# Layer 1 attention per block of tiles, an FFN product by seven block products, rows turned by DMAs, logit products on GpSimd

## The chip, the cores and the metric

The kernel runs on the 8 cores of one Trainium2 chip. The batch has 8 sequences and each core computes one of them, with the same program and no traffic between cores. The time is that of the slowest core, in microseconds of the device.

## The reference

Per sequence x is [2048, 1024]. Two layers follow one another, and both have the form x + attention(norm(x)) + ffn(norm(x)).

```
layer 0:  n = layernorm(x)
  q, k, v = n Wq^T, n Wk^T, n Wv^T;  decay = sigmoid(n Wd^T + bd)
  A[t,s] = (q_t . k_s)/32 * exp(log(decay_s + 1e-8) * (s - t - 1))   for s > t, else 0
  attn = (A v) Wo^T * out_scale
  ffn  = n w4(kernel) + bias + (n a) b          w4: round to 4 bits by the largest |w| / 7
layer 1:  n = layernorm(x)
  reads[t] = sum over s < t of gamma^(..t-s..) (n_t . n_(s-1)) (n_s W_write^T)
  attn = n + alpha * reads W_read^T
  ffn  = relu(n q(W1)^T + b1) q(W2)^T + b2       q(W): -1, 0 or 1 by the mean of |W|
```

Layer 0 looks forward (s > t) and layer 1 back (s < t). The second FFN product of layer 1 has an inner size of 4096.

## The kernel before

Everything is bf16 in the products with f32 sums; the ternary weights of layer 1 are fp8. Weights are multiplied with each other first (Wv with Wo, Wq with Wk, W_write with W_read), which saves projections. Rows come in 16 tiles `c` of 128; four tiles make a block `j` of 512. `group` (L211) emits the matmuls of one PSUM bank, eight banks in a ring. Each engine has a queue written in program order (`Queue`, L35), and every instruction waits on tokens of others; so the order of the code is the order on each engine. `Chan` (L70) is a DMA with its own semaphore. DMAs that change the type are issued by GpSimd (`pool`), others by SyncE (`sp`).

1. Wv and WoT are loaded, and their product made (L336 to L356). x tiles come by `x_load`; `ln0_a` makes statistics, `ln0_b` the normalised tile in one of two buffers `xna` and its logit product with Wd on VectorE (L378); `ln0_c` turns it by eight TensorE transposes with the identity (`ln_turn`, L295) and copies it into XN (`ln_land`, L313). `vproj` then projects the tile into V (L421). Wq and Wk come in beside it.
2. The product of Wq and Wk (L469), the 4-bit rounding of kern (L449), `gproj(0)` with the LoRA products between (`lora`, L495).
3. For each block j: `scores0(j)` (L593) over all later tiles, `gproj(j+1)`, and `out0(c)` (L644) for four tiles: FFN and attention of layer 0 in one PSUM sum, then the normalisation of layer 1, the residual tile with b2 added on GpSimd (L683), stored in `res_d`; `turn1` transposes the row for layer 1. `stat_unit` (L541) sums |W1| and |W2| over 32 loads of 1 MB on ScalarE. Near the end Ww and WrT are loaded (L817).
4. The product of Ww and WrT (L827), all 16 projections of layer 1 into V (L841), and 40 of the 64 units of `quant` (L748), each two VectorE operations on a 512 KB load (L731, L737).
5. For each block j: `scores1(j)` (L847), 32 groups of `ffn1` (L872), and `out1(c)` (L892), which for each half of the columns sums c + 1 attention matmuls and 32 FFN matmuls in one bank. VectorE adds the residual and SyncE stores the tile.

Of the kernel before, what the change touches and what calls it, by code (L numbers as in the profile page):

```python
# [82 lines left out]


def build_nc():
# [24 lines left out]
    ident_in = din("ident", [128, 128], BF16)  # L110
# [19 lines left out]
    ident = sb("identS", [128, 128], BF16)  # L130
# [12 lines left out]
    mask = [Rf[3][:, 512 * k:512 * k + 512] for k in range(3)]  # L143
    Bc = Rf[3][:, 1536:2048]
    DT = Rf[3][:, 2048:2560]
    b0r = Rf[3][:, 2560:3584]
    NG = R[3][:, 7168:7680]
# [13 lines left out]
    pbB = [b.ap().bitcast(BF16) for b in pb]  # L161
# [26 lines left out]
    wsum = cols(32)  # L188
# [22 lines left out]
    def group(b, pairs, osl=None, before=None, firsts=None):  # L211

        n = len(pairs)
        tok = None
        for k, pr in enumerate(pairs):
            lhs, rhs = pr[0], pr[1]
            toks = list(pr[2:])
            if k == 0:
                toks += [freed[b]]
                if before is not None:  # L220
                    toks += list(before)
# [20 lines left out]
    t_ident = ch_c[1].dma(act, ident[:, :], ident_in)  # L242
# [24 lines left out]
    ch_xp = [chan(f"xp{k}") for k in range(4)]  # L267
    ch_rs = [chan(f"rs{k}") for k in range(4)]
# [26 lines left out]
    def ln_turn(h, tok):  # L295

        n = h[0]
        o = xna[n % 2]
        b = take()
        t = None  # L300
        for dc in range(NC8):
            fn = (lambda p, dc=dc: p.transpose(pbB[b][:, dc * 128:(dc + 1) * 128],  # L302
                                               o[:, dc * 128:(dc + 1) * 128], ident[:, :]))
            if dc == 0:
                pe.quiet(fn, tok, freed[b], t_ident)
            elif dc < 7:
                pe.quiet(fn)
            else:
                t = pe.do(fn)
        nat_free[n % 2] = (t,)  # L310
        return b, t

    XN3 = XN.ap().rearrange("p (a c) -> p a c", a=NC8)  # L313

    def ln_land(bt, c, eng):
        b, t = bt
        tok = eng.do(lambda v: (v.copy if eng is act else v.tensor_copy)(
            XN3[:, :, PAD + 128 * c:PAD + 128 * c + 128],
            pbB[b].rearrange("p (a c) -> p a c", a=NC8)), t, t_z)
        freed[b] = tok  # L320
        return tok
# [41 lines left out]
    wd_tok = [None]  # L363

# [8 lines left out]
    def ln0_b(c):  # L373
        nrm[c] = ln_norm(h0[c], xr[c % 4])
        xr_free[c % 4] = nrm[c]

        o = xna[h0[c][0] % 2]
        lgt[c] = dve.do(lambda v: v.scalar_tensor_tensor(  # L378
            wdj, o, 1.0, wdr, ALU.mult, ALU.mult, accum_out=logit[:, c:c + 1]),
            wd_tok[0], nrm[c], lgt[c - 1] if c else None)  # L380
        if c + 4 < NCH:
            x_load(c + 4)

    def ln0_c(c):
# [7 lines left out]
    ch_q = [chan(f"wq{k}") for k in range(2)]  # L392
    ch_k = [chan(f"wk{k}") for k in range(2)]
    t_q, t_k = [], []
    for k in range(2):
        t_q.append(ch_q[k].dma(pool, R[3][:, k * 4096:(k + 1) * 4096], rows(Wq, 4 * k, 4), x_tok[3]))
        t_k.append(ch_k[k].dma(pool, R[4][:, k * 4096:(k + 1) * 4096], rows(Wk, 4 * k, 4), x_tok[3]))
    t_a = ch_c[4].dma(pool, aTs, aT_in)
    t_b = ch_c[5].dma(pool, bms, bm_in)

    t_vo2 = None
    for dc in range(8):
# [9 lines left out]
        if dc == 5:  # L412
            ln0_c(0)
# [3 lines left out]
    ln0_c(1)  # L417

# [13 lines left out]
    for c in range(NCH):  # L432
        if c + 4 < NCH:
# [3 lines left out]
        if c + 2 < NCH:  # L437
            ln0_c(c + 2)
        t_vp = vproj(c, Wvo, wvo_tok)


    t1 = dve.do(lambda v: v.tensor_scalar(ldt, logit, small[:, S_IN:S_IN + 1], None, ALU.add), lgt[15])
# [52 lines left out]
    def lora(dc, hf):  # L495
# [3 lines left out]
                    t_a, t_b, freed[b])  # L499
        src = kqf[dc // 2][:, (dc % 2) * 1024 + hf * 512:(dc % 2) * 1024 + hf * 512 + 512]  # L500
# [26 lines left out]
    st_land = [None] * 32  # L527

    def stat_load(u):
        k = u % 4  # L530
        if u < 16:
            dc, hh = divmod(u, 2)
            src = bass.AP(W1T.tensor, 128 * dc * DFF + hh * 2048, [[DFF, 128], [1, 2048]])
            dst = st_slot[k]
        else:
            src = rows(W2T, 2 * (u - 16), 2)
            dst = st_slot[k].rearrange("p (a c) -> p a c", a=2)
        fr = st_used[k] if u >= 4 else wf_tok[15]
        st_land[u] = ch_st[k].dma(sp, dst, src, fr)

    def stat_unit(n=1):  # L541

        for _ in range(n):
            u = st_n[0]
            if u >= 32:
# [4 lines left out]
                st_slot[k], st_slot[k], AF.Abs, accum_out=wsum[:, u:u + 1]), st_land[u])  # L550
            if u + 4 < 32:
# [41 lines left out]
    def scores0(j):  # L593
        g = g_sb[j % 2]
        for i in range(4 * j, NCH):
# [5 lines left out]
            tok = group(b, [(xn(ec, 128 * i, 128), g[:, ec * 512:ec * 512 + w], gt[j % 2][ec], xn_tok[i])  # L601
# [22 lines left out]
    res_tok = [None] * NCH  # L624

    rbuf = [xr[c % 4] for c in range(12)] + [PF[:, 1024 * k:1024 * k + 1024] for k in range(3)] + [xr[0]]

    def resid_load(c):
        if c < 4:
            fr = xr_free[c]  # L630
        elif c < 12:
            fr = res_tok[c - 4]
        elif c < 15:
            fr = t_o0[4 * (c - 12) + 3]
        else:
            fr = res_tok[8]
        xl_tok[c] = ch_xp[c % 4].dma(pool, rbuf[c], bass.AP(x_in.tensor, c * 128 * D, [[D, 128], [1, D]]), fr)
# [397 lines left out]
```

How the kernel before makes its waits and increments, by code:

```python
    def emit(self, eng):  # L55
        seen = {}
        for after, fn, sem, inc in self.prog:
            for tok in after:
                if tok is None:
                    continue
                s, v = tok
                if seen.get(s.name, 0) < v:
                    seen[s.name] = v
                    eng.wait_ge(s, v)
            inst = fn(eng)
            if inst is not None and inc:
                inst.then_inc(sem, inc)
```

## Time and profile before

| | |
|---|---|
| runs | 1057.0, 1057.2, 1060.67 us; median 1057.2 |
| profiled execution | 1057.54 us |
| span of its slowest core (core 2) | 1055.9 us; the eight are at 1047.0 to 1055.9 |
| granted clock, mean | 0.987 to 0.994 of full speed |
| TensorE busy | 1010.6 us, 96% |
| VectorE, ScalarE, GpSimd busy | 368.4, 309.4, 118.1 us |
| DMA | 129.7 MB |

A stretch's busy times say which engine works there; the idle time of an engine that is not the bottleneck costs nothing. The time of the run is the span of the slowest core and some 1.6 us around it.

### The profile page before, as it was taken

Reading aid. Unit: us, or ns where it says so; the run is one execution under the profiler, and the core shown is the slowest. Engines: PE = TensorE matmul, PEld = TensorE weight load, DVE = VectorE, ACT = ScalarE, POOL = GpSimd, SP = SyncE. Lnnn points to the kernel's source line nnn. Section 1 sums busy time; section 2 is a strip of 40 time slices with the busy share of each in tenths; the row PEclk is TensorE's granted clock in tenths of the full one; section 3 lists DMA queues with packets and bytes.
Section 4 is the critical chain, followed back from the end, with each engine's and each line's share of the span. In section 5 each row is a group of like instructions: output and inputs, shape, how many; then the busy total and the mean of one; then the engine's idle time right before and its main releaser. Section 6 shows DMA issues by size and latency. Waiting matters only on the chain.

```text
span 1055.9 us, 12814 instructions; the slowest of 8 cores (1047.0 to 1055.9 us)
## 1 busy us (share of the span) xinstructions
PE 1010.6 (96%) x4822; PEld 467.9 (44%) x4912; DVE 368.4 (35%) x549; ACT 309.4 (29%) x481; POOL 118.1 (11%) x113
## 2 busy tenths in 40 slices
PE   5899999999998976999999999999999999999998
PEld 1455434454453432444444444444444444444443
DVE  0586474144352744999980120000300001300000
ACT  0665328259374213332330014200034000133000
POOL 3100130042251845000000000000000000000000
PEclk9999999999999987999999999999999999999999
DMA  9996139279593887888852210012100112000001
GB/s 141 237 242 204 56 115 322 77 233 331 184 313 114 151 208 189 259 250 260 242 162 95 80 40 1 1 52 68 40 1 1 40 40 70 11 1 1 20 20 40
DMA packets 36973, 129.70 MB, mean 123 GB/s; under 512 B 3986, under 2 KB 4370, under 8 KB 34866
## 3 DMA queue, kind: packets, MB, share of 16 engines
q1 hardware_dynamic: 25170, 99.36, 29.7%
q0 software_dynamic: 11456, 29.43, 12.7%
q8 instruction: 40, 0.66, 0.2%
q14 instruction: 19, 0.16, 0.1%
q10 hardware_dynamic: 288, 0.10, 0.0%
HBM read 124.75 MB, written 16.78 MB: 134 GB/s over the span
## 4 chain that ended last, share of the span: by engine, by line
PE 86%; DMA 6%; POOL 4%; issue 2%; ACT 1%; DVE 1%; SPq 0%; ACTq 0%; DVEq 0%; POOLq 0%
PE pb L224 51%; PE pb L912 26%; PE pb L664 7%; DMA R<-WoT 2%; DMA P<-x 2%; DMA R<-W2T 2%; POOL R L81 2%; PE pb L302 1%; POOL XR L683 1%; DMA R<-WrT 1%; ACT R L549 1%; POOL XR L640 1%; DMA R<-negT 0%; DVE xnat L291 0%; PE pb L497 0%
## 5 line engine op out<-in xcount | busy, mean ns | idle before, releaser
L224 PE MATMUL pb<-XN,R 128*128 128x512 bf16 x1249 | 276.8, 379 | 1.6
L912 PE MATMUL pb<-R 128*128 128x512 fp8e4 x1024 | 226.2, 379 | 0.0
L878 ACT ACTIVATE R<-pb,smallS 128x512 bf16<-128x512 f32 x128 | 88.1, 688 | 391.3 <-PE pb L224 391.3
L224 PEld LDWEIGHTS pb<-XN,R 128*128 128x128 fp8e4 (+1 forms) x1280 | 124.5, 98 | 151.2 <-issue 2.8
L224 PE MATMUL pb<-R,XN 128*128 128x512 bf16 (+3 forms) x813 | 171.5, 366 | 1.0
L919 DVE TENSOR_TENSOR XR<-pb,XR 128x512 f32<-128x512 f32 x32 | 22.1, 692 | 426.3 <-PE pb L912 426.3
L912 PEld LDWEIGHTS pb<-R 128*128 128x128 bf16 x1024 | 100.2, 98 | 120.8
L224 PEld LDWEIGHTS pb<-R,XN 128*128 128x128 bf16 x832 | 79.2, 98 | 85.0 <-issue 0.4
L224 PE MATMUL pb<-R 128*128 128x512 bf16 x314 | 73.8, 394 | 6.5 <-DMA R<-WrT 5.4
L664 PE MATMUL pb<-R,XN 128*128 128x512 bf16 x251 | 63.7, 396 | 3.2 <-ACT R L332 2.7
L664 PE MATMUL pb<-V,P 128*128 128x512 bf16 x266 | 65.6, 386 | 0.9 <-DVE P L604 0.5
L549 ACT ACTIVATE R<-R 128x2048 f32<-128x2048 f32 x32 | 60.8, 1902 | 6.7 <-DMA R<-W2T 6.3
L912 PE MATMUL pb<-V,P 128*128 128x512 bf16 x255 | 61.4, 379 | 0.9
L224 PE MATMUL pb<-XN 128*128 128x512 bf16 (+3 forms) x315 | 58.9, 347 | 0.3
L224 PEld LDWEIGHTS pb<-R 128*128 128x128 bf16 x320 | 32.0, 101 | 46.9 <-issue 12.2
L332 ACT CAST V<-pb 128x512 bf16<-128x512 f32 x64 | 37.3, 588 | 48.3 <-PE pb L224 48.3
L683 POOL TENSOR_TENSOR XR<-XR,b2r 128x1024 f32<-128x1024 f32 x13 | 31.4, 2415 | 124.9 <-ACT XR L682 124.8
L672 DVE TENSOR_TENSOR XR<-pb,XR 128x512 f32<-128x512 f32 x26 | 17.6, 688 | 75.5 <-PE pb L664 72.9
L224 PEld LDWEIGHTS pb<-XN 128*128 128x128 bf16 x320 | 30.3, 98 | 29.8
L664 PEld LDWEIGHTS pb<-V,P 128*128 128x128 bf16 x272 | 27.1, 100 | 35.2 <-issue 4.7
L912 PEld LDWEIGHTS pb<-V,P 128*128 128x128 bf16 x272 | 26.6, 98 | 32.1
L664 PEld LDWEIGHTS pb<-R,XN 128*128 128x128 bf16 x256 | 25.4, 101 | 33.1 <-issue 7.0
(98 smaller groups left out, 637.6 us busy)
## 6 DMA issues: line engine op xcount, KB each, us to landing
R<-W1T SPq DMA_DIRECT2D x16, 1024.0 KB, 8.5
R<-W2T SPq DMA_DIRECT2D x16, 1024.0 KB, 11.2
XR<-W1T SPq DMA_DIRECT2D x19, 512.0 KB, 4.7
XR<-W2T SPq DMA_DIRECT2D x18, 512.0 KB, 4.7
XR<-x SPq DMA_DIRECT2D x16, 512.0 KB, 7.8
XR<-res_d SPq DMA_DIRECT2D x16, 512.0 KB, 3.8
out<-XR SPq DMA_DIRECT2D x16, 512.0 KB, 2.6
P<-W2T SPq DMA_DIRECT2D x14, 512.0 KB, 4.7
```

Source lines behind the costliest of these rows:

```text
L81: q.prog.append((after, lambda e: e.dma_start(dst, src, **kw), self.sem, 16))
L224: t.matmul(o, lhs, rhs, start=f, stop=l))
L302: fn = (lambda p, dc=dc: p.transpose(pbB[b][:, dc * 128:(dc + 1) * 128], o[:, dc * 128:(dc + 1) * 128], ident[:, :]))
L332: t = act.do(lambda s: s.copy(o, pb[b][:, 0:n]), tok, *after)
L549: st_used[k] = act.do(lambda s, k=k, u=u: s.activation(st_slot[k], st_slot[k], AF.Abs, accum_out=wsum[:, u:u + 1]), st_land[u])
L640: xb_tok[c] = pool.do(lambda g: g.tensor_add(rbuf[c], rbuf[c], b0r), xl_tok[c], t_b0)
L664: t.matmul(pb[bs[hf]][:, :], lhs, rhs, start=f, stop=l))
L672: t = dve.do(lambda v, hf=hf: v.tensor_tensor(buf[:, hf * 512:hf * 512 + 512], pb[bs[hf]][:, :], buf[:, hf * 512:hf * 512 + 512], ALU.add) ...
L683: tp = pool.do(lambda g: g.tensor_add(buf, buf, b2r[:, :]), tr, t_b2)
L878: t = act.do(lambda s: s.activation(hid(fc), pb[b][:, :], AF.Relu, bias=small[:, S_B1 + fc:S_B1 + fc + 1]), tok)
L912: t.matmul(pb[bs[hf]][:, :], lhs, rhs, start=f, stop=l))
L919: t = dve.do(lambda v, hf=hf: v.tensor_tensor(buf[:, hf * 512:hf * 512 + 512], pb[bs[hf]][:, :], buf[:, hf * 512:hf * 512 + 512], ALU.add) ...
```

## The change

- **Turning.** `ln_turn` issues one transposing DMA per tile on SyncE's queue, from the `xna` buffer straight into XN. The identity and `ln_land` are gone. The buffer is free when the DMA has landed and, in layer 0, when the logit product is made.
- **Logit product.** GpSimd multiplies the normalised tile with Wd into one of three f32 buffers, and ScalarE sums it.
- **Weights.** Ww and WrT are loaded where Wq and Wk were, and multiplied right after the layer 0 projections, ahead of Wq and Wk, which are loaded during them. kern is loaded after that product.
- **Blocks.** For each block j: `scores0`, four `out0`, `gproj(j+1)`, four `vproj` of layer 1, `scores1(j)`, and `pv1`, which adds the attention of layer 1 to the residual tile before it is stored in `res_d`. There are six residual buffers. The statistics are 64 loads of 512 KB. Quantisation starts in block 2.
- **FFN.** The first block's `out1` is the 32 FFN matmuls per half. In the other three blocks two tiles are taken together by `pair`: seven products of 16 matmuls each over half of the inner size, with five differences of hidden tiles and five sums or differences of W2 blocks as operands, and twelve adds into the residual.

```diff
+    def turn(self, q, dst, src, *after):
+        self.count += 16
+        q.prog.append((after, lambda e: e.dma_start_transpose(dst, src), self.sem, 16))
...
+    g_sb = R[1][:, 0:4096]
...
+    ch_tr = [chan(f"tr{k}") for k in range(2)]
+    def ln_turn(h, tok, c):
+        a = h[0] % 2
+        xn_tok[c] = ch_tr[a].turn(sp, XN3[:, :, PAD + 128 * c:PAD + 128 * c + 128], xna[a], tok, t_z)
+        nat_free[a] = (xn_tok[c],)
...
+        ln_turn(h0[c], nrm[c], c)
 
         o = xna[h0[c][0] % 2]
-        lgt[c] = dve.do(lambda v: v.scalar_tensor_tensor(
-            wdj, o, 1.0, wdr, ALU.mult, ALU.mult, accum_out=logit[:, c:c + 1]),
-            wd_tok[0], nrm[c], lgt[c - 1] if c else None)
+        wd_p[c] = pool.do(lambda g: g.tensor_tensor(wdp[c % 3], o, wdr, ALU.mult),
+                          wd_tok[0], nrm[c], lgt[c - 3] if c > 2 else None)
+        nat_free[h0[c][0] % 2] += (wd_p[c],)
...
+        lgt[c] = act.do(lambda s: s.activation(wdp[c % 3], wdp[c % 3], AF.Copy,
+                                               accum_out=logit[:, c:c + 1]), wd_p[c])
...
+    ch_w = [chan(f"w{k}") for k in range(8)]
+    t_ww, t_wr, t_q, t_k = [], [], [], []
     for k in range(2):
-        t_q.append(ch_q[k].dma(pool, R[3][:, k * 4096:(k + 1) * 4096], rows(Wq, 4 * k, 4), x_tok[3]))
-        t_k.append(ch_k[k].dma(pool, R[4][:, k * 4096:(k + 1) * 4096], rows(Wk, 4 * k, 4), x_tok[3]))
-    t_a = ch_c[4].dma(pool, aTs, aT_in)
-    t_b = ch_c[5].dma(pool, bms, bm_in)
+        t_ww.append(ch_w[k].dma(pool, R[3][:, k * 4096:(k + 1) * 4096], rows(Ww, 4 * k, 4), x_tok[3]))
+        t_wr.append(ch_w[2 + k].dma(pool, R[4][:, k * 4096:(k + 1) * 4096], rows(WrT, 4 * k, 4)))
...
     for c in range(NCH):
+        ln0_c(c)
         if c + 4 < NCH:
             ln0_a(c + 4)
         if c + 3 < NCH:
             ln0_b(c + 3)
-        if c + 2 < NCH:
-            ln0_c(c + 2)
         t_vp = vproj(c, Wvo, wvo_tok)
+        if c in (4, 6):
+            k = c // 2 - 2
+            t_q.append(ch_w[4 + k].dma(pool, R[0][:, k * 4096:(k + 1) * 4096], rows(Wq, 4 * k, 4), t_vo2))
+            t_k.append(ch_w[6 + k].dma(pool, R[1][:, k * 4096:(k + 1) * 4096], rows(Wk, 4 * k, 4)))
...
+    def scores1(j):
+        for i in range(4 * j + 4):
+            k = i - 4 * j
+            off = 128 * k if k > 0 else 0
+            n = TS - off
+            b = take()
+            prs = [(xkey(ec, i), xn(ec, TS * j + off, n)) for ec in range(8)]
...
+    def pv1(c):
+        m = c % 4
+        buf = rbuf[c]
+        for hf in range(2):
+            b = take()
+            tok = group(b, [(P[:, i * 512 + 128 * m:i * 512 + 128 * m + 128],
+                             V[:, i * 1024 + hf * 512:i * 1024 + hf * 512 + 512], p_tok[i], vtok[i][hf])
+                            for i in range(c + 1)])
+            t = dve.do(lambda v, hf=hf, b=b: v.tensor_tensor(
+                buf[:, hf * 512:hf * 512 + 512], pb[b][:, :], buf[:, hf * 512:hf * 512 + 512], ALU.add),
+                tok, b2_tok[c])
+            freed[b] = t
+        y_tok[c] = ch_ys[c % 6].dma(pool, bass.AP(res_d.tensor, c * 128 * D, [[D, 128], [1, D]]), buf, t)
...
         for k in scores0(j):
+            if j == 0 and 6 <= k < 14:
+                lora(k - 6, 0)
+                lora(k - 6, 1)
+            if j > 0 and k % 2 == 1:
                 stat_unit()
+        if j == 0:
+            for u in range(4):
+                stat_load(u)
+            for c in range(6):
+                resid_load(c)
+            for c in range(4):
+                resid_bias(c)
...
         for m in range(4):
             c = 4 * j + m
             t_o0[c] = out0(c)
+            if m == 0 and j > 0 and j < 3:
+                resid_load(c + 4)
+                resid_load(c + 5)
+            if m == 2 and j < 3:
+                resid_bias(4 * j + 4)
+                resid_bias(4 * j + 5)
+            stat_unit(3)
+            if c == 9:
+                thr_sums()
+        if j + 1 < NT:
+            for ec, t_g in gproj(j + 1):
+                if ec % 2 == 1:
+                    stat_unit()
+        if j == 2:
+            thr_scale()
+            for k in range(4):
+                stage_free[k] = st_used[k]
+        t_v1 = None
+        for m in range(4):
+            t_v1 = vproj(4 * j + m, Wp, wp_tok)
+            stat_unit()
+            if j == 2:
+                quant(1, t_g)
+            if j == 3:
+                quant(1 + m // 2, t_o0[15])
+        for i in scores1(j):
+            if i % 2 == 1:
+                stat_unit()
+                if j == 2:
+                    quant(1, t_g)
+                if j == 3:
+                    for k in range(4):
+                        stage_free[4 + k] = stage_free[4 + k] or t_v1
+                    quant(1, t_o0[15])
+        for m in range(4):
+            c = 4 * j + m
+            pv1(c)
+            stat_unit()
+            if j == 2:
+                quant(1, t_g)
+            if j == 3:
+                quant(3, t_o0[15])
+            if m in (1, 2) and j < 3:
+                resid_load(c + 5)
+            if m == 3 and j < 3:
+                resid_bias(4 * j + 6)
+                resid_bias(4 * j + 7)
...
+    sums = {"12+22": XR8[:, 0:8192], "21+11": XR8[:, 8192:16384], "11-22": R8[4][:, 8192:16384]}
+    s_tok = {}
...
+        s_tok[name, q] = dve.do(lambda v: v.tensor_tensor(
+            dst, a, b, ALU.add if op == "+" else ALU.subtract, saturate=False), w2_tok[31], *after)
...
+    dbuf = {"5": P[:, 0:2048], "2": P[:, 2048:4096], "1": P[:, 4096:6144], "6": P[:, 6144:8192],
+            "7": xnat[:, :]}
...
+        t1, t2 = slice(128 * m, 128 * m + 128), slice(128 * m + 128, 128 * m + 256)
+        lo, hi = slice(0, 16), slice(16, 32)
+        x, y = {"5": ((lo, t1), (hi, t1)), "2": ((lo, t2), (hi, t2)), "1": ((lo, t1), (hi, t2)),
+                "6": ((lo, t2), (lo, t1)), "7": ((hi, t1), (hi, t2))}[k]
+        dst = dbuf[k].rearrange("p (a c) -> p a c", a=16)
+        d_tok[k] = dve.do(lambda v: v.tensor_tensor(dst, Hv[:, x[0], x[1]], Hv[:, y[0], y[1]], ALU.subtract),
+                          h_tok[15] if k == "6" else h_tok[31], d_free[k])
...
+            prs = []
+            for f in range(16):
+                blk, bt = w2_blk(name, f)
+                if k == "3":
+                    prs.append((hid(f)[:, 128 * m:128 * m + 128], blk, h_tok[f], bt))
+                elif k == "4":
+                    prs.append((hid(16 + f)[:, 128 * m + 128:128 * m + 256], blk, h_tok[16 + f], bt))
+                else:
+                    prs.append((dbuf[k][:, f * 128:f * 128 + 128], blk, d_tok[k], bt))
+            b = take()
...
+        add, sub = ALU.add, ALU.subtract
+        if m == 0:
+            for k in "52167":
+                diff(k, m)
+        gather(product("3", "12+22"), ("12", add), ("22", add))
+        gather(product("4", "21+11"), ("21", add), ("11", add))
+        gather(product("5", "22"), ("11", add), ("12", sub))
+        store(c, 1, done["12"])
+        if m == 0:
+            diff("5", 2)
+        gather(product("2", "11"), ("21", add), ("22", sub))
+        store(c + 1, 0, done["21"])
+        if m == 0:
+            diff("2", 2)
+        gather(product("1", "11-22"), ("11", add), ("22", add))
+        if m == 0:
+            diff("1", 2)
+        gather(product("6", "11+12"), ("22", add))
+        store(c + 1, 1, done["22"])
+        if m == 0:
+            diff("6", 2)
+        gather(product("7", "21+22"), ("11", add))
+        store(c, 0, done["11"])
+        if m == 0:
+            diff("7", 2)
...
+    first3 = [(n, q) for n in ("12+22", "21+11", "11-22") for q in range(4)]
+    t_f2 = None
     for j in range(NT):
-        scores1(j)
         for fc in range(NF):
             ffn1(j, fc)
             if j == 0 and fc == 0:
-                quant(8)
-                quant(16, t_vp1)
-                quant(1, t_vp1)
-                for c in range(4):
+                quant(25)
+                for c in range(6):
                     res_load(c)
-        for m in range(4):
-            out1(4 * j + m)
-            if 4 * j + m + 4 < NCH:
-                res_load(4 * j + m + 4)
-    sp.prog.append((tuple(out_tok[12:]), lambda e: None, None, 0))
+            if j == 1 and fc == 0:
+                for n in ("11+12", "21+22"):
+                    for q in range(4):
+                        w2_sum(n, q, t_f2, s_tok["12+22", q], s_tok["21+11", q])
+        if j == 0:
+            for m in range(4):
+                t_f2 = out1(m)
+                for n, q in first3[3 * m:3 * m + 3]:
+                    w2_sum(n, q)
+                res_load(m + 6)
+        else:
+            for u in range(2):
+                c = 4 * j + 2 * u
+                pair(c)
+                for k in range(2):
+                    if c + k + 6 < NCH:
+                        res_load(c + k + 6)
```

## Rows read from the trace of the kernel before

**Rows 1.** The page: busy time of the engines; forty slices, clock and DMA.
```profile
PE 1010.6 (96%) x4822; PEld 467.9 (44%) x4912; DVE 368.4 (35%) x549; ACT 309.4 (29%) x481; POOL 118.1 (11%) x113
...
PEclk9999999999999987999999999999999999999999
DMA  9996139279593887888852210012100112000001
```

**Rows 2.** Stretches: us, busy (count) by engine, clock, DMA share, GB/s.
```profile
0.00:33.70 33.70, 17.53 (x63) 6.21 (x65) 1.72 (x14) 2.09 (x3) 8.83 (x20) 1.00 0.98 172
33.70:320.00 286.30, 284.56 (x1466) 135.96 (x1496) 148.59 (x253) 164.64 (x262) 58.84 (x46) 1.00 0.69 211
320.00:425.00 105.00, 84.43 (x396) 38.41 (x403) 52.09 (x90) 30.33 (x51) 50.45 (x47) 0.87 0.68 162
425.00:1051.80 626.80, 624.06 (x2900) 287.34 (x2950) 165.31 (x193) 112.37 (x168) 0.00 (x0) 1.00 0.24 74
```

**Rows 3.** Timeline of TensorE: start us, us, what, count.
```profile
52.33 0.61 PE L302 MATMUL pb<-identS,xnat 128*128 128x128 bf16 x8
...
56.23 0.61 PE L302 MATMUL pb<-identS,xnat 128*128 128x128 bf16 x8
...
109.93 27.79 PE L224 MATMUL pb<-R 128*128 128x512 bf16 x126
137.56 1.89 PE L224 MATMUL pb<-XN,R 128*128 128x512 bf16 x8
...
365.06 3.35 PE L664 MATMUL pb<-R,XN 128*128 128x512 bf16 x8
```

**Rows 4.** Waits of TensorE: us in total, times, longest.
```profile
PE pb L302 <- DVE xnat L291: 11.2, 3, 5.3
PE pb L224 <- DMA R<-WrT: 5.4, 2, 3.2
PE pb L664 <- ACT R L332: 2.7, 1, 2.7
```

**Rows 5.** Groups by line and form: busy us, mean ns.
```profile
L291 DVE TENSOR_SCALAR xnat<-XR,col 128x1024 bf16<-128x1024 f32 x29 | 30.4, 1048 | 4.4 <-ACT col L284 4.0 <-issue 0.3
...
L737 DVE SCALAR_TENSOR_TENSOR R<-XR,col,A 128x1024 fp8e4<-128x1024 f32 x19 | 24.3, 1279 | 0.0
...
L378 DVE SCALAR_TENSOR_TENSOR P<-xnat,P 128x1024 bf16<-128x1024 bf16 x16 | 19.6, 1226 | 1.7
...
L861 DVE SCALAR_TENSOR_TENSOR P<-pb,col,CV 128x512 bf16<-128x512 f32 x24 | 18.0, 751 | 23.2 <-PE pb L224 23.2
...
L672 DVE TENSOR_TENSOR XR<-pb,XR 128x512 f32<-128x512 f32 x26 | 17.6, 688 | 75.5 <-PE pb L664 72.9 <-POOL XR L640 2.6
...
L682 ACT ACTIVATE XR<-XR,col 128x1024 f32<-128x1024 f32 x13 | 16.2, 1242 | 22.3 <-DVE xnat L291 22.3
...
L731 DVE TENSOR_SCALAR A<-XR,col 128x1024 fp8e4<-128x1024 f32 x19 | 14.3, 753 | 1.9
```

**Rows 6.** Timelines: the first norm; a norm beside an add.
```profile
39.37 1.05 DVE L291 TENSOR_SCALAR xnat<-XR,col 128x1024 bf16<-128x1024 f32 x1 [4.04 <-ACT col L284]
...
348.55 2.75 DVE L291 TENSOR_SCALAR xnat<-XR,col 128x1024 bf16<-128x1024 f32 x1
...
348.38 2.36 POOL L640 TENSOR_TENSOR XR<-XR,R 128x1024 f32<-128x1024 f32 x1
```

**Rows 7.** DMAs (count, KB, us to landing); landing of x tiles; a stretch.
```profile
XR<-W1T SPq DMA_DIRECT2D x19, 512.0 KB, 4.7
...
XR<-x SPq DMA_DIRECT2D x16, 512.0 KB, 7.8
...
P<-aT POOLq DMA_DIRECT2D x1, 32.0 KB, 40.1
...
DMA to landing us min/median/max: 3.9/7.8/9.6
...
40.00:60.00 20.00, 19.84 (x121) 10.27 (x123) 17.78 (x32) 11.95 (x26) 1.03 (x2) 1.00 1.05 226
```

More of the change, by code:

```diff
@@ L141, in build_nc @@
     PF = P.ap().bitcast(F32)
[L143 to L147, printed above, removed]
+    mask = [Rf[0][:, 512 * k:512 * k + 512] for k in range(3)]
+    Bc = Rf[0][:, 1536:2048]
+    DT = Rf[0][:, 2048:2560]
+    b0r = Rf[0][:, 2560:3584]
+    NG = R[0][:, 7168:7680]
     A8b = sb("A8b", [128, 1024], FP8)
@@ L209, in build_nc, with group @@
     freed, take = ps_ring()
-    def group(b, pairs, osl=None, before=None, firsts=None):
+    def group(b, pairs, osl=None):
         n = len(pairs)
@@ L266, in build_nc @@
     ch_x = [chan(f"x{k}") for k in range(4)]
[L267 to L268 removed]
+    ch_ys = [chan(f"ys{k}") for k in range(6)]
     xr_free = [None] * 4
@@ L446, in build_nc, with ldb @@
     t_ld = act.do(lambda s: s.activation(ld, ldt, AF.Ln, bias=c_eld), t1, t_cst)
-    kqf = [Rf[0][:, 0:2048], Rf[0][:, 2048:4096], Rf[1][:, 0:2048], Rf[1][:, 2048:4096]]
-    ch_kn = [chan(f"kn{k}") for k in range(4)]
+    t_ldb = [None] * NT
+    ldb_c = [ldb_t, logit, ldt]
+    def ldb(j, i):
+        return ldb_c[j][:, i:i + 1]
+    for j in range(3):
+        t_ldb[j] = dve.do(lambda v, j=j: v.tensor_tensor(
+            ldb_c[j], ld, small[:, S_CT + 16 * j:S_CT + 16 * j + 16], ALU.mult), t_ld, t_small)
@@ new lines, in build_nc @@
+    G = R[5]
+    g_tok = [None] * 16
+    t_gm = None
+    for dc in range(8):
+        for hf in range(2):
+            b = take()
+            t_gm = group(b, [(R[0][:, k * 1024 + dc * 128:k * 1024 + (dc + 1) * 128],
+                              R[1][:, k * 1024 + hf * 512:k * 1024 + hf * 512 + 512],
+                              t_q[k // 4], t_k[k // 4]) for k in range(8)])
+            g_tok[2 * dc + hf] = ev_act_scale(
+                G[:, dc * 1024 + hf * 512:dc * 1024 + hf * 512 + 512], b, 1.0 / 32.0, t_gm)
@@ L504, in lora, with gproj @@
         wf_tok[2 * dc + hf] = t
-    gt = [[None] * 8 for _ in range(2)]
-    def gproj(j, between=None):
-        dst = g_sb[j % 2]
+    gt = [None] * 8
+    def gproj(j):
         for ec in range(8):
@@ L699, in build_nc @@
+    xrs = [XR[:, 1024 * k:1024 * k + 1024] for k in range(4)]
+    stage = st_slot + xrs
+    ch_g = [chan(f"g{k}") for k in range(8)]
+    stage_free = [None] * 8
+    order = [0, 1, 2, 3] * 8 + [0, 1, 4, 5, 6, 7] * 6
     q_n = [0]
@@ L917, in out1 @@
-        buf = xr[c % 4]
-        for hf in range(2):
-            t = dve.do(lambda v, hf=hf: v.tensor_tensor(
-                buf[:, hf * 512:hf * 512 + 512], pb[bs[hf]][:, :], buf[:, hf * 512:hf * 512 + 512], ALU.add),
-                toks[hf], r_tok[c])
-            freed[bs[hf]] = t
-        out_tok[c] = ch_out[c % 4].dma(sp, bass.AP(out.tensor, c * 128 * D, [[D, 128], [1, D]]), buf, t)
+            b = take()
+            tok = group(b, [(hid(fc)[:, 128 * m:128 * m + 128], w2q(fc, hf * 512, 512),
+                             h_tok[fc], w2_tok[fc]) for fc in range(NF)])
```

379 lines of the change are left out of this document (145 added, 234 removed).

## The prediction

> **What bounds the kernel now.** I read the page's busy shares and slices first, then the stretches, the waits, the timeline of TensorE, and last the costs of the operations that the change multiplies. TensorE is busy for 96% of the span, and no other engine passes 35% [rows 1], so what counts is matmuls and the few places where TensorE stands. The stretches say where these are [rows 2]: up to 33.7 us only 17.5 us are worked; from 33.7 to 320 and from 425 to 1051.8 the engine never rests; from 320 to 425 it is busy 84.4 of 105 us, at a mean granted clock of 0.87.
>
> The cost of one full matmul comes from a stage of nothing else: the Wq product has 128 of them, from 109.93 to 137.56 us, so 0.216 us each. A projected tile in layer 0 is 16 such matmuls and 8 transposes, with a period of 3.90 us (52.33 to 56.23), so a tile's transposes cost 3.90 - 3.45 = 0.45 us [rows 3]. From the loops of the code I count 4560 full-width matmuls (narrow score groups taken by their width): 984 us, and 32 tiles of transposes, 14 us; together 998. The span is 1055.9. The missing 57.5 us are 20 us at the start (33.7 less 64 x 0.216), 4 us of tail, and so some 33.5 us between 320 and 425. There the waits are 11.2 us for the normalised rows, 5.4 for WrT and 2.7 for an eviction [rows 4]; the rest is slow clock: eight matmuls at 365 us take 3.35 us, elsewhere 1.89 [rows 3]. That stretch is the end of layer 0, where tile after tile is short, each goes through VectorE, ScalarE and GpSimd, and the Ww and WrT loads share the queue with x.
>
> The profiled execution took 1057.54 us, 1.6 more than its span; the median of the runs is 1057.2, so the sum can be made against either.
>
> **Term 1, seven products.** A pair of tiles needs 2 x 2 x 32 = 128 matmuls of the second FFN product; the change makes 7 x 16 = 112. Six pairs: 96 fewer, 96 x 0.216 = -20.7 us. The price is on VectorE. Per pair there are 12 adds out of PSUM at 0.69 us (8.3 us) and five differences of 128x2048 bf16, which the trace does not have: the nearest bf16 row, 1.226 us for 1024 columns, bounds one at 2.45 us from above, and the cheapest 1024-column row, 0.753 us, at 1.5 from below; I take 2.45, so 12.3 us. Together 20.6 us in a pair's 24.2 us on TensorE. The first difference is wanted after two products, 6.9 us in, the second after 10.4, and so on, while VectorE makes one each 2.45 us; the second pair's differences come after the first's products, and by the end of the second pair all are over. The 20 sums of W2 blocks, 128x2048 in fp8, go by twice the 1.279 us of the fp8 row: 2.6 us each, 12 of them in the 55 us of the first out1 calls and 8 in the next FFN1's 55 us [rows 5]. VectorE is nearly idle there now, so I cost all of it at nothing; without that cover each pair would lose up to 12 us.
>
> **Term 2, transposes leave TensorE.** 32 x 0.45 = -14.3 us. The copies out of PSUM leave ScalarE and VectorE as well.
>
> **Term 3, the stretch from 320 to 425.** Layer 0 and layer 1 are now done in four blocks. Behind out0 of a block stand gproj of the next (64 matmuls, 13.8 us) and the projections of three older tiles (10.4 us), so the normalisation chain of its last tile, which I put at 6 us from its adds, statistics and norm plus a DMA, is covered in the first three blocks. Ww and WrT are loaded before 100 us. The statistics' 32 MB are spread over about 190 us, less than two thirds of what the queue moves at its best. I take away all 33.5 us and put back what the fourth block costs (term 5). Bounds: 33.5 if nothing returns, and 15 if half of it does.
>
> **Term 4, layer 0 paced by the new DMAs.** This is the largest cost. Each normalised tile goes into one of two buffers, and that is free only when its transposing DMA has landed and GpSimd has made its logit product. With a landing time L, two tiles take L + 0.1 + 0.8 us (hand-over and norm), and the first norm ends at 40.4 us [rows 6]. Tile 15 then has landed at 40.4 + 7.5(L + 0.9) + L, and its projection ends 3.45 us later, at 50.6 + 8.5 L. Without any wait it would end at 33.7 + 13.8 + 55.3 = 102.8. So the loss is 8.5 L - 52 us, and nothing below L = 6.1 us. No transposing DMA is in the trace. The same queue in the same stretch lands the 512 KB of an x tile in 3.9 to 9.6 us, median 7.8, while the DMA engines are full (share 1.05) and the GpSimd queue carries 8 MB of weights, as it will again; a small load that stands behind those 8 MB takes 40.1 us [rows 7]. A turn moves 256 KB, but stands behind an x tile in its queue, so I take 7.8: +14 us. Bounds: 0 from 3.9, +289 from 40.1. In the old kernel this projection ended at 109.9 us; I expect it near 117.
>
> The Trainium skill, "VectorE: DVE Perf Modes", The three transpose paths, has 390 ns for a 128x128 block on TensorE and 1309 ns by DMA, and in Rules for kernel authors prefers TensorE where PSUM will do. Its "DMA: Bandwidth & Descriptors" has 261 GB/s as the effective rate of transposing DMAs, under Latency and other measured facts. By the first, eight blocks in series would be an estimated 10.5 us and the sum 1039 us; by the second a tile's move is an estimated 1 us, and only the queue ahead of it would count. No row here tells them apart.
>
> GpSimd's product is bounded by its 128x1024 f32 add, 2.36 us [rows 6]. It also holds VectorE: the norm that starts at 348.55, beside an add that runs from 348.38, takes 2.75 us and not 0.8; so one norm follows the other at 2.36 + 0.1 + 0.8 = 3.3 us at best [rows 6]. That is just under the 3.45 us of a projected tile, so it costs nothing unless GpSimd is slower than this row. ScalarE's summing of the product (1.24 us by its 128x1024 row [rows 5]) fits beside its two evictions. Until 80 us six MB of x and the 8 MB of Wq and Wk pass, 14 MB in about 43 us [rows 7]; the 22 MB before the Wq product and 4 MB of turns need 80 us at that rate, so they are there by 120, and are wanted at about 145. kern, 4 MB, is asked for then, and lora wants it at about 190. No wait taken there: bounds 0 and 10.
>
> **Term 5, the fourth block.** Here no gproj covers. out0(12) to out0(15) last 5.2, 4.7, 4.3 and 3.9 us; VectorE needs 5 to 6 us a tile (two adds, statistics, the wait on ScalarE, a norm that may be held by GpSimd), so tile 15 is normalised some 10 us after out0(15), turned 4 to 8 us later, against 10.4 us of older projections: 4 us of waiting. Then scores1 pairs an eviction of 0.75 us with half a quantisation unit of 0.75 + 1.28 us, 1.77 us for 1.73 us of matmuls [rows 5], and pv1 reads P at once: 3 us for the lag. Both waits are long enough to bring the slow clock back for a group or two, at 1.5 us each [rows 3]: +10 us. Bounds 2 and 25.
>
> **Term 6, quantisation.** From the projection of tile 12 to out1(0) TensorE has 64 + 116 + 116 + 256 matmuls, 119 us, and 7 us more until the last W2 row is wanted. VectorE has 50 units at 2.03 us, 12 x 0.75 + 2 and 8 x 0.69 us of evictions, and 5 us of tile 15: 123 us. At the 95% at which it can be kept busy that is 130: +3.5 us. Bounds 0 and 20.
>
> **Sum.** 1057.5 - 20.7 - 14.3 - 33.5 + 14 + 10 + 3.5 = 1016.5 us; I predict 1016, 3.9% less.
>
> **Rivals.**
> A, slower than before: the transposing DMA lands late. This is one mechanism, the two-buffer loop of term 4. With everything else as above, 1002.5 + 8.5 L - 52 passes 1057.5 at L = 12.6 us. For it: no such DMA has been seen here, the engines are full, and a landing of 40 us is there on the GpSimd queue. Against it: the SP queue never passes 9.6 us with twice the bytes. At L = 15 the kernel takes about 1078 us. Chance 0.11.
> B, VectorE becomes the bound in the second half of layer 1: its 123 us hold no spare time, and a unit that waits 0.4 us for its 512 KB load adds 20 us. About 1035 us. For it: 50 of 64 units now share VectorE with evictions on which TensorE waits. Against: the loads of these units land in 4.7 us, and four to six are under way at a time [rows 7]. Chance 0.17.
> C, everything is covered: turns land in under 6 us, tile 15 is in time. Terms 4 to 6 fall to 4 us together: 993 us. For it: a turn has half an x tile's bytes. Chance 0.17.
> D, the turns land in 10 to 12.5 us: 1035 to 1056 us, and within 0.5% at its end. Chance 0.10.
> The forecast, 1000 to 1030 us, has 0.45.
>
> Of the time, 0.5% is 5 us, about what a measurement of this kernel can tell from no change. Faster by more than that: 0.45 + 0.17 + 0.17 and most of D, 0.86. Within: 0.04. Slower: 0.10. The range that leaves out half of C and all of A runs from 987 to 1050.
>
> **What would show it.** Right: L912's successor has 16-matmul groups in the last three blocks and the FFN stretch of a block is some 7 us shorter; no matmul with the identity; the first projection ends at 110 to 120 us, with TensorE waiting on DMAs into XN; landing of the turns at 6 to 9 us; norms in that stretch of 2 to 3 us beside GpSimd's product; between blocks a clock of 1.00 until the fourth. Wrong: first projection ending before 105 us or after 130; waits on the differences or W2 sums in the last 450 us; TensorE standing before out1(0) for over 10 us; a slow clock in the stretch from 40 to 110 us, which would make the small waits of term 4 dear.

## The result and the profile after

The changed kernel takes 1051.9 us (median of 7 runs, lowest 1050.33) against 1057.2 us; the ratio is 0.9938, 95% interval 0.992 to 0.9956. It is faster by 0.6%, where I had forecast 3.9%, and lies above my range. In some executions, whatever the kernel, the cores of one half of the chip take longer at a lower clock; ratios and intervals leave these out, and as the profiled execution is one of them on cores 4 to 7, I read core 1, whose span of 1049.3 us is the longest of the other four.

The stretches of core 1, with columns as in [rows 2] (the engines are TensorE, its weight loads, VectorE, ScalarE and GpSimd):

```profile
33.90:151.50 117.60, 79.10 (x320) 33.22 (x321) 47.51 (x64) 49.76 (x110) 41.54 (x26) 0.81 0.94 187
151.50:560.00 408.50, 405.42 (x1945) 186.86 (x1944) 188.16 (x301) 173.40 (x313) 91.74 (x66) 1.00 0.52 160
560.00:700.00 140.00, 137.11 (x633) 62.15 (x632) 119.13 (x130) 26.64 (x41) 4.51 (x5) 0.98 0.73 234
700.00:1045.30 345.30, 345.30 (x1602) 156.43 (x1599) 122.06 (x125) 66.00 (x96) 0.00 (x0) 1.00 0.10 37
```

TensorE rests for 38.5 us between 33.9 and 151.5 us, and its mean granted clock there is 0.81. From 151.5 us on it rests for 6 us in all, where in the kernel before it rested for 20.6 us between 320 and 425 [rows 2]. The waits of TensorE (us in total, times, longest), against [rows 4]:

```profile
PE pb L229 <- DMA XN<-xnat: 38.5, 4, 14.1
...
PE pb L648 <- DVE P L607: 2.6, 2, 2.2
PE pb L229 <- DVE P L683: 2.1, 1, 2.1
```

The timeline of TensorE gives their place, against [rows 3]:

```profile
33.94 13.97 PE L229 MATMUL pb<-R 128*128 128x512 bf16 x64 [0.76 <-ACT R L311]
61.96 5.27 PE L229 MATMUL pb<-R,XN 128*128 128x512 bf16 x16 [14.05 <-DMA XN<-xnat]
73.83 26.87 PE L229 MATMUL pb<-R,XN 128*128 128x512 bf16 x112 [6.60 <-DMA XN<-xnat]
111.53 6.07 PE L229 MATMUL pb<-R,XN 128*128 128x512 bf16 x16 [10.83 <-DMA XN<-xnat]
124.57 27.09 PE L229 MATMUL pb<-R,XN 128*128 128x512 bf16 x112 [6.97 <-DMA XN<-xnat]
151.50 55.42 PE L229 MATMUL pb<-R 128*128 128x512 bf16 x256
```

There are two clusters of waits. Between them seven tiles run through (112 matmuls in 26.9 us, the first few at the slow clock), and so do the last seven. After each wait 16 matmuls take 5.3 to 6.1 us instead of 3.6: the granted clock fell to 0.50 in the waits (55 to 62 us and 105 to 111 us). SyncE's queue says what goes on in a cluster (start us, us, what):

```profile
40.48 1.33 SPq L86 DMA_TRANSPOSE XN<-xnat  x1
...
45.75 5.04 SPq L86 DMA_TRANSPOSE XN<-xnat  x1
50.84 10.54 SPq L81 DMA_DIRECT2D XR<-x  x1
62.78 8.37 SPq L86 DMA_TRANSPOSE XN<-xnat  x1
...
75.15 1.22 SPq L86 DMA_TRANSPOSE XN<-xnat  x1
76.42 0.59 SPq L81 DMA_DIRECT2D XR<-x  x1
...
95.29 4.94 SPq L86 DMA_TRANSPOSE XN<-xnat  x1
100.28 10.50 SPq L81 DMA_DIRECT2D XR<-x  x1
```

A turning DMA holds the queue for 1.2 us when all is well, and for 5 to 9.4 us in a cluster; one plain x load in each cluster, 0.6 us elsewhere, is held for 10.5 us. GpSimd issued Ww and WrT at 39.8 to 43 us and Wq and Wk at 90.8 to 99 us, each as a cluster begins. The landing of the turns, first for 74 to 90 us, then for 48 to 74 us:

```profile
DMA to landing us min/median/max: 3.7/3.8/4.4
```

```profile
DMA to landing us min/median/max: 13.1/20.5/27.9
```

One is below the 7.8 us of my row of x tiles [rows 7], the other 1.7 to 3.6 times as long. Of the sixteen turns of layer 0 ten land in 3.0 to 4.4 us and six, three in each cluster, in 13.1 to 29.0. The DMA view of core 1 for 40 to 74 us, while Ww and WrT move; the two queues from 62 to 70 us; and the total of the page after and before:

```profile
DMA packets 4473, 5.67 MB, mean 167 GB/s; under 512 B 2197, under 2 KB 2197, under 8 KB 4471
...
q0 software_dynamic: 2112, 4.19, 77.2%
q1 hardware_dynamic: 2359, 1.45, 20.6%
```

```profile
q0 software_dynamic: 543, 1.08, 84.3%
q1 hardware_dynamic: 533, 0.46, 23.0%
```

```profile
DMA packets 75296, 138.07 MB, mean 129 GB/s; under 512 B 38210, under 2 KB 38594, under 8 KB 75234
...
DMA packets 36973, 129.70 MB, mean 123 GB/s; under 512 B 3986, under 2 KB 4370, under 8 KB 34866
```

There are 34,224 more packets under 512 B than before, 1070 for each of 32 turns, so some 245 bytes a packet. The GpSimd queue's packets in that window have 2 KB as they land. The queue of the turns and x tiles (q1) and that of the load (q0) send about as many packets, 2359 and 2112, and so the load takes 77% of the engines' time and the turns and x tiles 21%: 199 ns and 48 ns for each packet on its engine.

Costs that answer to [rows 5]:

```profile
L364 POOL TENSOR_TENSOR P<-xnat,P 128x1024 f32<-128x1024 bf16 x16 | 34.3, 2142 | 61.6 <-DVE xnat L294 50.8 <-ACT P L371 7.2 <-DVE col L282 1.5
...
L943 DVE TENSOR_TENSOR P<-V 128x2048 bf16<-128x2048 bf16 x24 | 28.5, 1219 | 141.8 <-ACT V L859 141.8
...
L916 DVE TENSOR_TENSOR R<-R 128x2048 fp8e4<-128x2048 fp8e4 x12 | 26.6, 2286 | 0.0
...
L294 DVE TENSOR_SCALAR xnat<-XR,col 128x1024 bf16<-128x1024 f32 x16 | 24.4, 1525 | 48.3 <-DMA XN<-xnat 44.4 <-ACT col L287 3.6
```

### The profile page after: what moved, and what is told of

It reads as the page before. It is cut to its first block, busy times and chain, and to the rows that moved or that the text cites. A ratio compares the mean times of both kernels' runs of the same rounds, so it can differ in the third digit from the quotient of the medians.

```text
span 1066.6 us, 12751 instructions; the slowest of 8 cores (1038.7 to 1066.6 us)
## 1 busy us (share of the span) xinstructions
PE 1003.9 (94%) x4560; PEld 449.2 (42%) x4560; DVE 475.5 (45%) x631; ACT 318.5 (30%) x561; POOL 146.4 (14%) x117
## 4 chain that ended last, share of the span: by engine, by line
PE 81%; DMA 9%; DVE 6%; issue 2%; POOL 1%; ACT 0%; DVEq 0%; ACTq 0%; SPq 0%; POOLq 0%
PE pb L229 70%; PE pb L648 11%; DMA XN<-xnat 5%; DVE R L750 4%; DMA R<-WoT 2%; DMA R<-W2T 1%; POOL R L81 1%; DVE A8b L744 1%; DVE xnat L294 1%; PE pb L507 0%; DVE A L744 0%; DVE R L589 0%; DVE R L701 0%; ACT R L311 0%; ACT P L371 0%
## 5 line engine op out<-in xcount | busy, mean ns | idle before, releaser
L859 ACT ACTIVATE V<-pb,smallS 128x512 bf16<-128x512 f32 x128 | 87.9, 687 | 339.8 <-PE pb L229 339.8
L229 PEld LDWEIGHTS pb<-R,XN 128*128 128x128 bf16 x576 | 58.1, 105 | 110.2 <-issue 80.7
L229 PE MATMUL pb<-R,P 128*128 128x512 fp8e4 x384 | 83.9, 379 | 0.0
L554 ACT ACTIVATE R<-R 128x1024 f32<-128x1024 f32 x64 | 67.3, 1052 | 12.4 <-DMA R<-W1T 8.4
L972 DVE TENSOR_TENSOR R<-pb,R 128x512 f32<-128x512 f32 x60 | 39.5, 688 | 64.1 <-PE pb L229 64.1
L229 PEld LDWEIGHTS pb<-R,P 128*128 128x128 bf16 x384 | 37.6, 98 | 45.3
L229 PE MATMUL pb<-R,V 128*128 128x512 fp8e4 x256 | 55.6, 379 | 0.4 <-DVE R L750 0.4
L229 PE MATMUL pb<-XR,XN 128*128 128x512 bf16 x256 | 55.9, 379 | 0.0
L229 PEld LDWEIGHTS pb<-R 128*128 128x128 bf16 x320 | 34.0, 107 | 47.9 <-issue 40.6
L667 POOL TENSOR_TENSOR R<-R,b2r 128x1024 f32<-128x1024 f32 x16 | 37.7, 2358 | 69.2 <-ACT R L666 69.2
L656 DVE TENSOR_TENSOR R<-pb,R 128x512 f32<-128x512 f32 x32 | 21.8, 688 | 51.4 <-PE pb L648 39.9
```

The costliest lines, as they stand in the source:

```text
L554: st_used[k] = act.do(lambda s, k=k, u=u: s.activation(st_slot[k], st_slot[k], AF.Abs, accum_out=wsum[:, u:u + 1]), st_land[u], t_ldb[2])
L656: t = dve.do(lambda v, hf=hf: v.tensor_tensor(buf[:, hf * 512:hf * 512 + 512], pb[bs[hf]][:, :], buf[:, hf * 512:hf * 512 + 512], ALU.add) ...
L667: b2_tok[c] = pool.do(lambda g: g.tensor_add(buf, buf, b2r[:, :]), tr, t_b2)
L859: t = act.do(lambda s: s.activation(hid(fc), pb[b][:, :], AF.Relu, bias=small[:, S_B1 + fc:S_B1 + fc + 1]), tok)
L972: done[blk] = dve.do(lambda v, blk=blk, op=op: v.tensor_tensor(r[blk], r[blk] if op == ALU.subtract else pb[b][:, :], pb[b][:, :] if op == ...
```

## The experiments

**Theory.** While a load of another queue is in flight, each DMA engine takes its packets and those of the turn in alternation. A turn has 67 packets of some 245 bytes per engine; beside packets of 199 ns it needs an estimated 67 x 0.247 = 16.5 us instead of 3.7. (The first turn of each cluster landed in 21.2 and 19.8 us; the estimate leaves 3 to 5 us of that unexplained.) Two bursts of 8 MB so stop the projections twice. **Rivals:** the turn is slow whenever engines are full; two buffers are too few; GpSimd's product holds the norms; the blocks or the seven products gained less than counted.

**e1.** Layer 0 as it was, the rest as changed.

```diff
-        ln_turn(h0[c], nrm[c], c)
...
-        wd_p[c] = pool.do(lambda g: g.tensor_tensor(wdp[c % 3], o, wdr, ALU.mult),
-                          wd_tok[0], nrm[c], lgt[c - 3] if c > 2 else None)
-        nat_free[h0[c][0] % 2] += (wd_p[c],)
+        lgt[c] = dve.do(lambda v: v.scalar_tensor_tensor(
+            P[:, 6144:7168], o, 1.0, wdr, ALU.mult, ALU.mult, accum_out=logit[:, c:c + 1]),
+            wd_tok[0], nrm[c], lgt[c - 1] if c else None)
...
     def ln0_c(c):
-        lgt[c] = act.do(lambda s: s.activation(wdp[c % 3], wdp[c % 3], AF.Copy,
-                                               accum_out=logit[:, c:c + 1]), wd_p[c])
+        pe_turn(h0[c], nrm[c], c)
```

`pe_turn` is the eight transposes and ScalarE's copy of the kernel before; it is called two tiles ahead of the projection, as there.

> The changed kernel with the layer 0 stretch as it was before (eight transposes on TensorE, copy by ScalarE, logit product on VectorE); blocks, seven products and the layer 1 turns by DMA stay. Theory (packets): in layer 0 a turning DMA in flight beside loads of the GpSimd queue is stretched from 3.7 to 12 us or more, and that alone eats the gain: the stretch ends near 110 us instead of 151.5, total 1051.9 - 41 = 1011 us (1005 to 1018). Rival (the blocks and seven products gained little, the loss is spread): total over 1030 us.

Measured 1014.4 us, ratio 0.9556 (0.9529 to 0.9583). On this chip the kernel before took 1062.8. The projections end at 113.9 us. With layer 0 undone the kernel gains 3.8 points; 3.3 were missing. The same 16 MB of weights are loaded beside this stretch, and from 33.9 to 113.9 us TensorE rests for 2.5 us in all, against 38.5 in the changed kernel's stretch.

**e2.** As e1, with the product on GpSimd and the sum on ScalarE.

> As e1, but the logit product stays on GpSimd and its sum on ScalarE: only the turning of layer 0 is undone. Theory (packets): 1008 to 1020 us, within 8 us of e1; ScalarE has 3.9 us of work per tile of 3.9 us and may set the pace. Rival (GpSimd's product holds VectorE's norms, which took 1.3 to 3.8 us beside it, and that makes the waits): 1035 us or more.

Measured 1017.2 us, 0.9571 (0.9538 to 0.9603), not to be told from e1. It is the turning, not the logit product.

**e3.** Wq and Wk later.

```diff
-        if c in (4, 6):
-            k = c // 2 - 2
-            t_q.append(ch_w[4 + k].dma(pool, R[0][:, k * 4096:(k + 1) * 4096], rows(Wq, 4 * k, 4), t_vo2))
-            t_k.append(ch_w[6 + k].dma(pool, R[1][:, k * 4096:(k + 1) * 4096], rows(Wk, 4 * k, 4)))
...
+    for k in range(2):
+        t_q.append(ch_w[4 + k].dma(pool, R[0][:, k * 4096:(k + 1) * 4096], rows(Wq, 4 * k, 4), t_vo2))
+        t_k.append(ch_w[6 + k].dma(pool, R[1][:, k * 4096:(k + 1) * 4096], rows(Wk, 4 * k, 4)))
     t_a = ch_c[4].dma(pool, aTs, aT_in, *nat_free[0])
```

> The changed kernel, Wq and Wk loaded only after the last layer 0 projection instead of beside tiles 4 to 6. Theory (packets): the second cluster of waits (99 to 125 us) goes, the first (48 to 74) stays: the stretch ends near 127 us, the 27.6 us product of Ww and WrT covers the 8 MB, total 1026 to 1032 us. Rival (turns are slow because the DMA engines are full with x tiles as well): the waits shrink by less than 10 us, total over 1042 us.

Measured 1029.2 us, 0.9694 (0.9673 to 0.9716), 2.4 points better than the changed kernel. Its waits and timeline on TensorE (core 0) show the first cluster and no second; the last fourteen tiles run through:

```profile
PE pb L229 <- DMA XN<-xnat: 21.5, 3, 11.0
```

```profile
55.21 6.01 PE L229 MATMUL pb<-R,XN 128*128 128x512 bf16 x16 [6.64 <-DMA XN<-xnat]
72.26 2.29 PE L229 MATMUL pb<-R,XN 128*128 128x512 bf16 x5 [11.04 <-DMA XN<-xnat]
...
82.05 51.14 PE L229 MATMUL pb<-R,XN 128*128 128x512 bf16 x220 [3.77 <-DMA XN<-xnat]
133.02 52.18 PE L229 MATMUL pb<-R 128*128 128x512 bf16 x236
```

The total is as expected; the stretch ends at 133.0 us, later than the 127 I had put. From 92 to 108 us only x tiles and turns are in flight, both in SyncE's queue. The DMA engines' share is 1.00 to 1.01 there, and the turns issued from 84 to 108 us land in 3.0 to 5.1 us. So full engines alone do not slow a turn, and that rival falls.

**e4.** As e3, and Ww and WrT in pieces.

```diff
+        if c % 2 == 0:
+            w_piece(c // 2)
```

`w_piece` issues 512 KB of Ww and 512 KB of WrT on GpSimd's queue.

> As e3, and Ww and WrT come as 8 pairs of 512 KB loads, one pair after every second tile's logit product, instead of 8 MB at once. The same bytes in the same stretch. Theory (packets): a pair is in flight for some 3 us, so a turn is delayed by that at most, the stretch ends at 105 to 115 us, total 1005 to 1018 us. Rival (bytes): 18 MB in the stretch still fill the engines, total over 1026 us.

Measured 1033.7 us, 0.9736 (0.9714 to 0.9759): a miss, and no better than e3. The cores part widely: core 6 takes 1013.6 us and core 3 takes 1031.5. On core 3 the queue of SyncE and the waits of TensorE:

```profile
41.72 1.32 SPq L86 DMA_TRANSPOSE XN<-xnat  x1
...
47.93 6.05 SPq L86 DMA_TRANSPOSE XN<-xnat  x1
...
56.69 3.22 SPq L86 DMA_TRANSPOSE XN<-xnat  x1
...
64.67 1.22 SPq L86 DMA_TRANSPOSE XN<-xnat  x1
...
70.96 4.48 SPq L86 DMA_TRANSPOSE XN<-xnat  x1
```

```profile
PE pb L229 <- DMA XN<-xnat: 16.8, 5, 6.0
PE pb L229 <- ACT P L373: 4.1, 1, 4.1
```

At least six of the sixteen turns hold the queue for 3 to 6 us. The landing of all sixteen on this core (38 to 120 us):

```profile
DMA to landing us min/median/max: 3.2/8.9/15.7
```

Ten of them land in 8.8 us or more. A pair's 264 packets take 3.3 us at 199 ns on 16 engines, so a turn that gave way to one pair, packet for packet, would land in an estimated 7 us. The packet theory sizes the bursts roughly, and it does not size this run; what adds the rest is open. The total is where the rival of the bytes had put it. The pairs delay ten turns by some 5 to 12 us where one burst delays three by 9 or more, and small loads are no cure in this loop. Why core 3 waits 16.8 us for turns and core 6 only 8.3 is open.

**e5.** As e3, plus 4 MB of plain f32 by another queue.

```diff
+        if c == 6:
+            t_x = [ch_w[8 + k].dma(act, Rf[k][:, 0:4096].rearrange("p (a c) -> p a c", a=4),
+                                   rows(Wq, 4 * k, 4), t_vo2) for k in range(2)]
```

> e3, plus two loads of 2 MB f32 without a change of type, issued by ScalarE's queue beside tile 6, into buffers that nothing reads (Wq and Wk are loaded over them later). No load of the GpSimd queue is in flight then. Theory (packets: the turn shares each DMA engine packet by packet with any other queue that has work): the turns issued while these 4 MB move, some 12 us, take over 6 us instead of 3.7 and TensorE waits for one or two of them; total 4 to 14 us over e3. Rival (only loads of the GpSimd queue, which change the type, hold the turns): turns stay at 3 to 5 us, total within 2 us of e3.

Measured 1041.0 us, 12 over e3, in a single execution and so without an interval. The DMA view of core 2 for 101 to 118 us, and the landing of turns in 100 to 118 us:

```profile
q10 hardware_dynamic: 1056, 4.19, 74.3%
q1 hardware_dynamic: 1643, 1.02, 28.2%
```

```profile
DMA to landing us min/median/max: 16.0/16.5/17.0
```

Landing goes to 16.0 to 17.0 us (two turns), from 3.0 to 5.1 us in e3 at the same tiles, beside packets of another hardware queue; from 110 to 114 us the two queues sent 333 and 336 packets. So it takes neither GpSimd nor a change of type. TensorE waits 9.0 us there, where e3 has no wait.

**e6.** Three buffers in layer 0.

```diff
-    xna = [xnat[:, 0:1024], xnat[:, 1024:2048]]
+    xna = [xnat[:, 0:1024], xnat[:, 1024:2048], R[5][:, 0:1024]]
+    bi = lambda n: n % 3 if n < 16 else n % 2
```

> The changed kernel with three buffers of normalised rows in layer 0 instead of two. Two-buffer loop of my prediction (latency): three tiles per landing, the loss of 49 us falls to some 20, total about 1025 us. Packets (throughput: one turn passes in 12 us whatever is queued behind it): at most one more turn is under way in each cluster, the loss stays at 40 us or more, total 1042 to 1053 us.

Measured 1055.3 us, 0.9928 (0.9905 to 0.995), the same as the changed kernel's 0.9938 and just above the 1053 I had given. TensorE still waits 40.2 us for turns. The loop of two buffers, the mechanism of my term 4 and rival A, is not what costs.

**e7.** e1 without the seven products: `out1` in all four blocks, no `diff` and no `w2_sum`.

> e1 with the second FFN product of all four blocks by 32 matmuls per half, no differences and no W2 sums: the seven products alone are undone. If they bring what was counted, 96 x 0.216 = 20.7 us more than e1, 1031 to 1038 us. Rival (the adds and differences cost TensorE something): less than 17 us more.

Measured 1035.9 us, 0.9741 (0.9719 to 0.9763). The difference to e1 on the same reference is 0.0185 of 1062.7, 19.7 us (give or take 3.7), or 21.5 by the medians: term 1 as counted. Its VectorE work is hidden: from 620 to 1000 us TensorE is busy for 379.1 of 380 us in e1.

**e8.** The kernel before with the logit product on GpSimd alone.

> The kernel before with only the logit product moved to GpSimd and its sum to ScalarE, turns on TensorE. In flight beside it are the Wq and Wk loads as before. My costing: nothing, within 4 us of the kernel before. Rival (GpSimd's product holds each norm until it ends, 2.1 us, and ScalarE has 3.9 us of work per tile): 5 to 15 us slower.

Measured 1062.7 us, 1.0002 (0.999 to 1.0014). The product is free within 1.5 us.

**e10** and **e12.** e1 with the layer 1 rows turned on TensorE as well.

```diff
-        ln_turn(h, tn, c)
+        ln1_open.append((c, h, tn))
```

The row is turned after the next tile's `out0` and copied by VectorE.

> e1 with the layer 1 rows turned on TensorE as well, copied by VectorE: no turning DMA at all. If the layer 1 turns by DMA are hidden: 16 x 0.45 = 7 us of TensorE more, total 3 to 10 us over e1. Rival (the turns in layer 1 make waits of their own): equal to e1 or faster.

> The kernel of e10 once more, with more rounds for an interval: no turning DMA in either layer, blocks and seven products kept. If the layer 1 turns by DMA saved what was counted (7 us), its ratio to the kernel before lies at 0.960 to 0.965, against 0.9556 of e1. Rival (they saved nothing): 0.953 to 0.958.

e10 took 1012.7 and 1014.1 us, too few for an interval. e12: 1013.7 us, 0.9577 (0.9553 to 0.9601), below the 0.960 to 0.965 of my costing and inside the rival's 0.953 to 0.958. Against e1's 0.9556 that is 2 us, and with both intervals 6 at most: of the 7.2 us of transposes taken from TensorE in layer 1 most seem to be given back. e1 waits 3.2 us for P in pv1 (written at its L711 and L714), and e12 has no such row:

```profile
PE pb L676 <- DVE P L635: 2.2, 1, 2.2
PE pb L233 <- DVE P L711: 2.1, 1, 2.1
...
PE pb L233 <- DVE P L714: 1.1, 2, 0.9
```

```profile
PE pb L676 <- DVE P L635: 2.6, 2, 2.2
...
PE pb L319 <- DVE xnat L299: 0.5, 2, 0.3
```

**e13.** e12 with Wq and Wk late, as in e3.

> e12 with Wq and Wk loaded after the last layer 0 norm instead of beside tiles 4 to 6. With turns on TensorE nothing waits for a small-packet DMA, so by the packet theory their place does not matter: within 4 us of e12. Rival (the loads of the GpSimd queue also slow the x tiles enough for TensorE to wait): 4 us or more faster.

Measured 1013.7 us, 0.9574 (0.9552 to 0.9597), equal to e12. The place of the same 8 MB, worth 2.4 points in e3, is worth nothing that these runs can tell where no turning DMA stands beside them. e1, e12 and e13 all beat both kernels; they are 4.2 to 4.4% faster than the one before. Two kernels that I had planned have no result: a layer 0 stretch turned by DMA with no weight load beside it at all (e9), and one that changes from TensorE to DMA when Ww and WrT are through (e11). So no run shows whether turns by DMA in layer 0 can beat e1.

## Why the prediction was wrong

**Term 4 is the step that failed.** I took one landing time for all turns, 7.8 us, "stands behind an x tile in its queue", from the row of x tiles [rows 7], and put the loss at 14 us. The turns of layer 0 have two kinds of landing time, 3.0 to 4.4 us (ten turns) and 13.1 to 29.0 us (six), and none near 7.8. The first projection ended at 151.5 us, against 102.8 without waits: the loss is 48.7 us, 38.5 of waits and 10 of slow clock, to which term 4 had given nothing. With it in place of 14 my sum is 1016.5 + 34.7 = 1051.2 us; 1051.9 was measured. The row I chose is of transfers in packets of 2 to 8 KB, as 30,496 of the 36,973 packets on the page before are; 512 KB of it tell nothing of 256 KB in packets of some 245 B. I did not ask how many packets a turn would have.

The Trainium skill, "DMA: Bandwidth & Descriptors", SWDGE vs HWDGE vs iDMA, says that each DMA engine has 16 internal queues and goes round them in turn, and calls a packet the boundary at which it changes. The trace agrees for the bursts: 543 packets of one queue beside 533 of the other from 62 to 70 us. It does not account for e4. By the Trainium skill's figures that I had cited, a tile would take an estimated 10.5 us (eight blocks of 1309 ns, "VectorE: DVE Perf Modes", The three transpose paths) or 1 us (261 GB/s, "DMA: Bandwidth & Descriptors", Latency and other measured facts). With no other queue's burst beside it a whole tile landed in 3.0 to 4.4 us.

**Rivals.** D named the right time (1035 to 1056), and that is luck: it let every turn land in 10 to 12.5 us. A, slower than before, did not come. Both rest on the two-buffer loop, and e6 shows that a third buffer brings nothing. I had weighed "the GpSimd queue carries 8 MB of weights, as it will again" and passed over that the change puts 16 MB beside the tiles, in two bursts.

**Term 1** was right: 20.7 us counted, 19.7 to 21.5 measured (e7). The difference takes 1.22 us, half of the 2.45 I took, and a W2 sum 2.29 of 2.56.

**Terms 2, 3, 5 and 6.** From 151.5 to 1045.3 us core 1 took 893.8 us for what I count as 4080 matmuls, 881; the difference is 13, where terms 5 and 6 gave 13.5. So the old stretch's 33.5 us went. The parts fit less well than the total. TensorE's waits there are 5.9 us, all but 0.4 of it for P; none is for tile 15 or for a quantisation unit, for which I had 4 and 3.5 us, and the other 7 us are not traced. Term 2's layer 1 half, 7 us, brought about 2 and at most 6 (e12). That the corrected sum comes within 1 us is in part luck. It means that some other loss there is smaller than I had it, and I did not separate them: the VectorE lag before pv1 is the one place that shows.

**GpSimd.** The product took 2.14 us and the norms beside it 1.5 us on the mean, both below the 2.36 and 2.75 us of [rows 6], and cost nothing that e2 and e8 can tell.

**What I said would show it.** I wrote that the first projection ending after 130 us, and a slow clock from 40 to 110 us, would make it wrong: both came.

## What to carry to other kernels

Before a transfer is moved to another path, count its packets, not its bytes, and ask which loads are in flight beside it: in the bursts of this kernel a DMA with packets of some 245 B got about one packet for each of the load's 2 KB (4 KB in e5). A transfer on which the next matmul waits should not share its stretch with a burst that nothing waits for. A change of several parts should be tried part by part: here the seven products, the blocks and the turns of layer 1 were worth 4.4%, and the turns of layer 0 cost 3.8 points of it.

## What the hardware showed that I had not expected

- A turning DMA of 256 KB lands in 3.0 to 5.1 us with x tiles of its own queue beside it. Beside an 8 MB load of another queue it lands in 13.1 to 29.0 us, and beside 4 MB of plain f32 of a hardware queue in 16 to 17 us. In layer 1, where loads of 512 KB move now and then, the sixteen turns landed in 3.0 to 6.7. Plain x tiles take 5.0 us without the load; in e1, beside it, 9.5.
- It holds the queue that issues it: 1.2 us without such a load, up to 9.4 us in a cluster, and then 10.5 us more on the plain DMA behind it. With a single queue for turns and x tiles the next x tile is late too.
- VectorE subtracts two bf16 tiles of 128x2048 in 1.22 us; a sum or difference of two fp8 tiles of that size takes 2.29 us.
